# The gate's product as seven half-size products over pairs of chunks

### Which function is being tuned?

```python
# layer 0
x = x + attention(group_norm(x))        # 8 heads, T = 1024, with relative bias; then w_out
# layer 1
u = group_norm(x)                       # statistics per group of 32 channels
gate = sigmoid(einsum('bcnd,ed->bcne', u, W) + b)     # D = 1024, W is 1024 x 1024
gated = u * gate
x = x + where(abs(gated) < threshold, 0.0, gated)
```

### What does the change do?

Two chunks are taken together as a pair: the product of the 2x2 blocks of W (512x512 each) with the 2x2 blocks of U (512 inner rows by 512 columns) is made by seven products of blocks or of sums of blocks in place of eight. One product has 4 output tiles of 12 matmuls, so a pair has 28 units of 12 matmuls, and the kernel 56. Results of the products are summed in float32 in SBUF by VectorE (`read_bank`); products 1, 4, 5 and 6 of a pair yield output tiles. Sums of W's blocks are made on GpSimd during the heads, split into two float16 parts like the blocks themselves, and all seven operands are written to DRAM; four fit in SBUF, and the others are read back in a ring of four. Sums of U's blocks are made on VectorE and GpSimd. U's tiles are overwritten by the sums, so ScalarE normalises each output tile's U anew (`u_again`), and the final sum with x is made in place and stored from there. Heads of all operands of U are made on ScalarE and rests on GpSimd.

```diff
-W_HEADS = {(0, 3): 0} | {(h - 1, 5): h for h in range(1, 8)}
-W_RESTS = {(0, 7): 0, (7, 3): 7} | {(h, 0): h for h in range(1, 7)}
+W_HEADS = {(2 * i + q // 2, 3 + 2 * (q % 2)): (i, q) for i in range(4) for q in range(4) if (i, q) < (3, 2)}
+W_RESTS = {(2 * i + (q + 1) // 2, 0 if q % 2 else 6): (i, q) for i in range(4) for q in range(4) if (i, q) < (3, 2)}
+W_RESTS |= {(7, 1): (3, 2), (7, 2): (3, 3)}
 DVE_J = tuple(j for j in range(TB) if j not in POOL_J)
 ENGINES = 5
-YBUFS = 4
-UNITS = NCH * TB
-PIECES = UNITS + 1
+QB4 = TB // 2
+PRODUCTS = 7
+STEPS = PRODUCTS * QB4
+UNITS = NCH // 2 * STEPS
+OUT_PRODUCTS = (1, 4, 5, 6)
+PIECES = NCH * TB + 1
+RING = 4
+OBUFS = 3
...
+        w_scr = nc.dram_tensor("gate_operands", (PRODUCTS, 2, P, QB4, CH), F16, kind="Internal").ap()
...
-        w_in_stage = xT[:, 0:TB // 2, :].rearrange("p a (b e) -> p (a b) e", b=2)
+        w_in_stage = [xT[:, i, :].rearrange("p (k h e) -> p k h e", k=2, h=2) for i in range(QB4)]
+        w_sums = xT[:, QB4, :].rearrange("p (q e) -> p q e", q=4)
+        w_spill = xT[:, QB4 + 1, :].bitcast(F16)[:, 0:6 * CH].rearrange("p (m l e) -> p m l e", m=3, l=2)
+        WHs, WLs = (w[:, :, :].rearrange("p (s a) (b e) -> p s (a b) e", s=RING, b=2) for w in (WH, WL))
...
+        BH, BL = ([view(QB4 * CH // 2, F16).rearrange("p (i n) -> p i n", i=QB4) for _ in range(RING)] for _ in range(2))
+        U11, U21, U22, X = (view(QB4 * CH).rearrange("p (i n) -> p i n", i=QB4) for _ in range(4))
...
+        sum2 = [yT[:, t, :] for t in range(QB4)]
+        sum3 = [yT[:, QB4 + t, :] for t in range(QB4)]
+        gated = [xrT[:, s, :] for s in range(OBUFS)]
+        gate = [xrT[:, s, :] for s in (3, 6, 7)]
...
+        XO = [(0, k) for k in range(TB)] + [(1, k) for i in range(QB4) for k in (i, QB4 + i)]
+        XO += [(c + 2, k) for c, k in XO]
+
+        def outproj_at(p, s):
+
+            if p == 0 and 2 <= s < 2 + QB4:
+                return XO[TB + 2 * (s - 2):TB + 2 * (s - 2) + 2]
+            if p == 0 and 2 * QB4 <= s < 4 * QB4:
+                return XO[2 * s:2 * s + 2]
+            return []
+
+        def norms_at(p, s):
+
+            tasks = [(0, QB4 + s)] if p == 1 and s < QB4 else []
+            if 2 <= s < 2 + QB4:
+                tasks += [(1, s - 2)] + ([(1, QB4 + s - 2)] if p == 0 else [])
+            return [(p, c, k) for c, k in tasks]
+
+        def next_norms_at(p, s):
+
+            if p == 1:
+                return []
+            return [(1, 0, s - 11)] * (11 <= s < 11 + QB4) + [(1, 1, QB4 + s - 16)] * (16 <= s < 16 + QB4)
+
+        def heads_at(p, s):
+
+            tasks = [(7 * p + 1, s)] if p == 1 and s < QB4 else []
+            for m, at in ((2, 3), (3, 3 if p == 0 else 8), (4, 10), (5, 12), (6, 12)):
+                tasks += [(7 * p + m, s - at)] * (0 <= s - at < QB4)
+            tasks += [(7, s - 19)] * (p == 0 and 19 <= s < 19 + QB4)
+            return tasks
...
+            def store_w(i):
+
+                sp.wait_ge(w_lo, 4 * i + 4)
+                for l, w in enumerate((WHs, WLs)):
+                    sp.dma_start(w_scr[0:RING, l, :, i, :].rearrange("m p e -> p m e"), w[:, :, i, :]).then_inc(w_st, 16)
+                sp.dma_start(w_scr[RING:, :, :, i, :].rearrange("m l p e -> p (m l) e"),
+                             w_spill.rearrange("p m l e -> p (m l) e")).then_inc(w_st, 16)
...
+            for q in range(2 * PRODUCTS):
+                for t in range(QB4):
+                    if q:
+                        for n in pieces_of(QB4 * (q - 1) + t):
+                            store_y(n)
+                o = q + RING
+                if o < 2 * PRODUCTS:
+                    sp.wait_ge(mm_rdy, QB4 * (q + 1))
+                    for l, w in enumerate((WHs, WLs)):
+                        sp.dma_start(w[:, o % RING, :, :], w_scr[o % PRODUCTS, l]).then_inc(w_back[o % RING], 16)
...
+            def bank_free(p, m, t):
+
+                if m == 2:
+                    pe.wait_ge(gate_rdy, 16 * p + t + 1)
+                elif p or m:
+                    pe.wait_ge(bank_rd, reads_before(p, m, t) + 1 - QB4)
+                elif t >= 2:
+                    pe.wait_ge(os_lo, NCH)
+
+            def operand_ready(o, i):
+
+                pe.wait_ge(b_hi, HEADS.index((o, i)) + 1)
+                pe.wait_ge(b_lo, RESTS.index((o, i)) + 1)
+                if i == 0 and o >= RING:
+                    pe.wait_ge(w_back[o % RING], 32 * (o // RING))
+
+            def tile_product(o, i, t, a=0, z=CH, to=None):
+
+                s, m = o % RING, o % PRODUCTS
+                for l, (wp, bp) in enumerate(((WHs, BH), (WHs, BL), (WLs, BH))):
+                    mm = pe.matmul(bank(t if to is None else to)[:, a:z], wp[:, s, i, t * P:(t + 1) * P], bp[s][:, i, a:z],
+                                   start=(i == 0 and l == 0 and m not in (1, 5)), stop=(i == QB4 - 1 and l == 2),
+                                   skip_group_check=m in (1, 5))
+                return mm
+
+            for k in range(QB4):
                 outproj(0, k)
-
-
-            for n in range(PIECES):
-                cc, e, a, z = piece(n)
-                s = cc % 2
-                if n >= 4:
-                    pe.wait_ge(gate_rdy, n - 3)
-                elif n % 2 == 0:
-
-                    pe.wait_ge(os_lo, n + 2)
-                for k in range(TB):
-                    if k == TB // 2 and cc + 1 < NCH:
-                        outproj(cc + 1, e)
-                    if e == 0:
-                        wait_u_rest(pe, cc, k)
-                    for l, (wp, gp) in enumerate(((WH, GH), (WH, GL), (WL, GH))):
-                        mm = pe.matmul(bank(n % 4)[:, 0:z - a], wp[:, k, e * P:(e + 1) * P], gp[s][:, k, a:z],
-                                       start=(k == 0 and l == 0), stop=(k == TB - 1 and l == 2))
-                mm.then_inc(mm_rdy, 1)
+            pe.wait_ge(w_lo, 16)
+            for p in range(NCH // 2):
+                for m in range(PRODUCTS):
+                    o = PRODUCTS * p + m
+                    together = 2 if (p, m) in ((0, 0), (0, 2)) else 1
+                    for t0 in [0] + list(range(together, QB4)):
+                        tiles = range(t0, t0 + (together if t0 == 0 else 1))
+                        for t in tiles:
+                            for cc, k in outproj_at(p, QB4 * m + t):
+                                outproj(cc, k)
+                            bank_free(p, m, t)
+                        if (p, m, t0) == (1, PRODUCTS - 1, QB4 - 1):
+                            for half in range(2):
+                                for i in range(QB4):
+                                    mm = tile_product(o, i, t0, half * CH // 2, (half + 1) * CH // 2, (t0, 6)[half])
+                                mm.then_inc(mm_rdy, 1)
+                            continue
+                        for i in range(QB4):
+                            if t0 == 0:
+                                operand_ready(o, i)
+                            for t in tiles:
+                                mm = tile_product(o, i, t)
+                                if i == QB4 - 1:
+                                    mm.then_inc(mm_rdy, 1)
+                            if o == 0 and t0 == 0:
+                                outproj(0, QB4 + i)
...
+            def w_head(i, q):
+
+                if q == 0:
+                    act.wait_ge(w_ld[i], 32)
+                    to, src = WHs[:, 0:2, i, :], w_in_stage[i][:, :, 0, :]
+                elif q == 1:
+                    act.wait_ge(w_st, 48 * i)
+                    to, src = w_spill[:, 2, 0, :], w_in_stage[i][:, 1, 1, :]
+                elif q == 2:
+                    act.wait_ge(w_sum, 4 * i + 3)
+                    to, src = WHs[:, 2:4, i, :], w_sums[:, 0:2, :]
+                else:
+                    act.wait_ge(w_sum, 4 * i + 4)
+                    to, src = w_spill[:, 0:2, 0, :], w_sums[:, 2:4, :]
+                nc.scalar.activation(to, src, ACT.Copy, scale=W_UP).then_inc(w_hi, 1)
...
+            def normalise(p, c, k):
+
+                cc, i = 2 * p + c, k % QB4
...
+                nc.scalar.activation(norm_tile(c, k), xT[:, k, cc * CH:(cc + 1) * CH], ACT.Identity,
                                      bias=nmr[:, k:k + 1], scale=rstd[:, k:k + 1]).then_inc(u_rdy, 1)
...
+            def operand_head(o, i):
+
+                p, m = o // PRODUCTS, o % PRODUCTS
+                if o >= RING:
+                    act.wait_ge(mm_rdy, QB4 * (o - RING) + QB4)
+                if m < 2:
+                    k = QB4 * m + i
+                    nc.scalar.activation(BH[o % RING][:, i, :], xT[:, k, 2 * p * CH:(2 * p + 1) * CH], ACT.Identity,
+                                         bias=nmr[:, k:k + 1], scale=rstd[:, k:k + 1]).then_inc(b_hi, 1)
...
+                nc.scalar.activation(BH[o % RING][:, i, :], operand_tile(o, i), ACT.Copy).then_inc(b_hi, 1)
...
+            def u_again(n):
+
+                p, m, t, e, cc, a, z = piece(n)
+                if n >= OBUFS:
```

(203 more changed lines are left out.)

205 lines of the change are left out of this document (92 added, 113 removed).

### Where does the old version spend its time?

The page is one execution under the profiler, slowest core; times in us unless marked ns, Lnnn a source line. Parts: engine busy times, 40 slices in busy tenths (PEclk is TensorE's granted clock), DMA queues, the critical chain, the costliest instruction groups (busy, mean ns, idle before and its releaser), DMA issues.

```text
span 522.5 us, 9793 instructions; the slowest of 8 cores (503.2 to 522.5 us)
## 1 busy us (share of the span) xinstructions
PE 479.3 (92%) x3976; PEld 263.8 (50%) x3976; DVE 355.5 (68%) x534; ACT 311.4 (60%) x451; POOL 160.9 (31%) x128
## 2 busy tenths in 40 slices
PE   0799959889999999999999799779999999999996
PEld 0333444455656656565656478434444444444444
DVE  1588688888787868687989549896666544443224
ACT  2569768765867867677878684664343434333232
POOL 0000063342241515051424231034454544343212
PEclk9889978878888888889999899689999999999999
DMA  7999944001405032141211242013111111111111
GB/s 213 325 338 333 310 43 102 9 1 21 145 3 164 3 86 80 37 130 27 59 29 50 93 151 82 1 32 93 47 61 40 62 41 61 40 42 60 41 61 60
DMA packets 22844, 46.74 MB, mean 89 GB/s; under 512 B 8768, under 2 KB 11328, under 8 KB 21776
## 3 DMA queue, kind: packets, MB, share of 16 engines
q1 hardware_dynamic: 22800, 46.13, 28.6%
HBM read 34.93 MB, written 8.42 MB: 83 GB/s over the span
## 4 chain that ended last, share of the span: by engine, by line
PE 78%; DVE 13%; ACT 3%; DMA 3%; issue 2%; SPq 0%; DVEq 0%; ACTq 0%
PE ps L831 31%; PE ps L610 9%; PE ps L639 6%; PE ps L679 4%; PE ps L680 4%; PE ps L561 3%; PE ps L566 3%; PE ps L703 3%; PE ps L711 3%; PE ps L705 3%; PE ps L684 2%; DMA xT<-x 2%; DVE area L1243 2%; PE ps L643 2%; PE ps L534 2%
## 5 line engine op out<-in xcount | busy, mean ns | idle before, releaser
L831 PE MATMUL ps<-area,WH 128*128 128x512 f16 (+1 forms) x528 | 153.8, 374 | 0.2 <-DVE area L1364 0.2
L1027 POOL TENSOR_TENSOR area<-area 128x1024 f16<-128x1024 f32 x24 | 51.7, 2153 | 153.7 <-ACT area L952 153.7
L831 PE MATMUL ps<-area,WL 128*128 128x512 f16 (+1 forms) x264 | 98.7, 374 | 0.0
L1226 DVE TENSOR_REDUCE mxp<-ps 128x1 f32<-128x512 f32 x128 | 82.1, 682 | 14.2 <-PE ps L643 12.4
L952 ACT ACTIVATE area<-area 128x1024 f16<-128x1024 f32 x64 | 67.6, 1057 | 26.5 <-PE ps L711 24.9
L831 PEld LDWEIGHTS ps<-area,WH 128*128 128x128 f16 x528 | 51.7, 98 | 55.4 <-issue 1.6
L944 ACT ACTIVATE area<-ps 128x512 f32<-128x512 f32 x128 | 70.5, 589 | 13.1 <-PE ps L684 6.2
L1243 DVE TENSOR_TENSOR area<-area 128x1024 f16<-128x1024 f32 x40 | 53.7, 1343 | 18.5 <-ACT area L952 16.9
L1084 POOL TENSOR_TENSOR yT<-xrT,xT 128x512 f32<-128x512 f32 (+1 forms) x32 | 40.0, 1250 | 80.9 <-DVE xrT L1380 80.9
L1378 DVE TENSOR_TENSOR xrT<-area,yT 128x512 f32<-128x512 f32 (+1 forms) x33 | 34.2, 1035 | 39.8 <-ACT yT L1001 38.4
L679 PE MATMUL ps<-area 112*128 112x512 f16 x128 | 53.9, 421 | 3.4 <-DMA area<-max_row 3.3
(11 more groups left out here) (168 smaller groups left out, 765.8 us busy)
## 6 DMA issues: line engine op xcount, KB each, us to landing
xT<-x SPq DMA_DIRECT2D x16, 1024.0 KB, 15.3
xT<-x_own SPq DMA_DIRECT2D x8, 1024.0 KB, 7.7
out<-yT SPq DMA_DIRECT2D x31, 256.0 KB, 2.4
xT<-W SPq DMA_DIRECT2D x8, 512.0 KB, 5.0
WL<-w_qk SPq DMA_DIRECT2D x1, 1792.0 KB, 22.0
area<-bias_vectors SPq DMA_DIRECT2D x16, 96.0 KB, 3.1
area<-area SPq DMA_DIRECT2D x24, 64.0 KB, 2.1
area<-bias_vectors SPq DMA_DIRECT2D x16, 48.0 KB, 6.6
```

The costliest lines, as they stand in the source:

```text
L831: mm = pe.matmul(bank(n % 4)[:, 0:z - a], wp[:, k, e * P:(e + 1) * P], gp[s][:, k, a:z], start=(k == 0 and l == 0), stop=(k == TB - 1 and ...
L1027: nc.gpsimd.tensor_tensor(Plo[j % 2], P32[j % 2], Phi[j % 2], ALU.subtract).then_inc(lo_pool, 1)
L1226: nc.vector.tensor_reduce(mxp[:, i, half:half + 1], MB, AX.X, ALU.max).then_inc(m_free, 1)
```

### How long did it take before?

| what | value |
|---|---|
| time, median of 3 | 523.91 us (522.53 to 524.43) |
| profiled execution, its own time | 524.28 us |
| its span on core 5, the slowest | 522.5 us |
| TensorE matmul busy | 479.3 us, 92% of the span |
| VectorE busy | 355.5 us, 68% |
| ScalarE busy | 311.4 us, 60% |
| GpSimd busy | 160.9 us, 31% |
| gate product (line 831), matmuls | 528 with W's head, 264 with its rest |

### Faster or slower?

The edit cost 5.1% of the run time.

The changed kernel took 550.39 us (548.8 to 552.25, 6 runs) against 523.93 us for the kernel before in the same session: ratio 1.0507, 95% interval 1.0456 to 1.0557. The forecast was 519.5 us; the kernel became 5% slower. On some cores of an execution the granted clock stays at 0.81 in the heads, on others it is higher, up to 1.00, and the core that ends last and so sets the time is one at 0.81, before and after.

What follows compares the result with a forecast made beforehand. TensorE was taken to bound the kernel in the gate stage. From 523.9 us, less 20.3 for matmuls, plus 9 tail, 4 stall, 0 start and 3 heads, came 519.6 us; predicted 519.5 us, range 508 to 530.

Steps and rivals of the forecast that it cites:

- stalls: Start of the second pair in the gate: ScalarE reaches the second product's operands late, four banks absorbing most; 4 us added.
- the tail: After TensorE's last gate matmul: the queue grows about 0.6 us per unit over twelve units; 9 us added with half tiles.
- the heads: Stage before the gate: VectorE's larger rests of W, mostly hidden, add 3 us in the last head, where VectorE leads.
- TensorE's saving: Gate stage: 672 full matmuls replace 768, so 96 at 0.212 us, 20.3 us, leave the path.
- the start: Gate's start: about 3 us gained from needing four tiles of U, not eight, lost again to VectorE's sums and outputs; 0.
- The ring: Gate products 1, 4, 5, 6: multiply with U, absolute value, normalising anew, sigmoid take 3.15 us against a 2.54 us unit.
- The rival named in the forecast: Gate: ring costs 3.5 us per unit with hand-overs, stalls at pair starts double, giving 530 us; slower had chance 0.22.

### Why was the prediction wrong?

**The main cause.** The gate's products do get cheaper, as forecast, but TensorE then stands and waits for the engines around it. With all work behind the sigmoid left out (no second normalising, multiply, absolute value, threshold or sum with x) the changed kernel took 506.34 us in place of 550.39; with that work kept and only its order changed in three places it took 528.3 us, still 0.6% more than the kernel before in its session. In the changed kernel's trace TensorE has 21.6 us of gaps between its first and last gate matmul, 9.6 us more of matmul time than without that work, nearly all of it by the lowered clock, and a tail of 17.0 us in place of 5.1. The forecast's terms were 20.3 us off for the products, 4 on for stalls, 9 for the tail and 3 for the heads, -4.3 in all. The traces have 19.0 off, and 28.8, 11.9 and 2.8 on, +24.5 in all. The stalls are 24.8 of the 28.8 us between the two.

**TensorE's saving: right.** The forecast took off 96 matmuls at 0.212 us, 20.3 us; at the 0.216 us from start to start it would be 20.7. With the work behind the sigmoid left out, the way from the end of the heads to the last matmul was 19.0 us shorter than in the kernel before.

**The stalls: the step that failed.** For TensorE's waits in the gate stage the forecast had "the four banks absorb most of it ... 4 us of stall", for ScalarE's late operands of the second pair's second product, and 0 net for the start. Measured against the run without the work behind the sigmoid, which has the same matmuls, the stage is 28.9 us longer (186.0 against 157.1): 19.3 us more gaps (21.6 against 2.3) and 9.6 us more of matmul time (164.4 against 154.8 us). The stall that the forecast named is there, in the place and of the size that it gave: 4.1 us in three gaps at the start of the second pair. What it had at nothing is the rest. In the first pair, TensorE waited 8.7 us for a 0.7 us sum of VectorE that stood in VectorE's queue behind two sums of U's blocks and the multiply and threshold of two output tiles; moving the output-projection steps of this place two units later took the gap to 0.6 us, let one of 3.8 us appear behind it, and brought 5.3 us. In the second pair's fourth product 5.9 us came from GpSimd: I had no term for that engine, although its instructions went from 128 to 188 and its busy time from 160.9 to 249.5 us. Having the operand's head and rest made two steps earlier brought only 1.6 us, no more than the shift between sessions, with GpSimd still busy 10.20 of 11 us there.

**The clock had no term either.** A gap was priced by its own length. The 8.7 us gap is followed by 6 us at granted clock 0.51, 1.2 GHz; the windows with the gaps around 450 and 480 us have mean clocks of 0.76 and 0.61. Of the 9.6 us of added matmul time 8.6 follow from the granted clock (10.3 us lost to it in the stage against 1.7 without the work behind the sigmoid). The 9.6 us are a third of the stage's loss.

**The ring and the tail: right in mechanism, 3 us short.** The ring is the closed chain of multiply, absolute value, normalising anew and sigmoid, and back to the next unit's multiply. The forecast was 3.15 us per unit and 9 us on the tail; the trace shows 3.33 us and 11.9 us. The term that was mis-sized is the multiply, 1.26 us in the ring and not 1.03; 0.1 us of hand-overs was left out, and normalising and sigmoid took 0.17 us less than forecast. Normalising anew ahead of the absolute value, the same instructions in another order, took the round to 2.28 us, the tail to 7.4 us and the kernel from 550.39 to 536.37 us. This is the largest gain of any single change of order.

**The heads: the number right, half of its reason missing.** Forecast 3 us, measured 2.8 us on the core at clock 0.81. The forecast counted VectorE's larger rests of W alone. Leaving out GpSimd's 16 sums of W's blocks, with VectorE's rests kept, took back about half of the delay on such cores (heads ending at 331.2 us on average against 333.0, and 329.3 in the kernel before), so the agreement is partly luck. On a core not held at 0.81 the heads end 17.7 us later (core 0, 310.7 against 328.4 us); it costs nothing only because slower cores end last.

**The rival named in the forecast** had 3.5 us per round and doubled stalls, 530 us. It had the right sign, and again too little for the stalls: the first pair's gap, GpSimd and the clock behind the gaps are not in it.

What the runs leave open: with the order changed in all three places the stage is still 171.2 us against 157.1. GpSimd is nearly full at 469 to 474 us; that taking work from it would give those microseconds back was not tried.

### What carries over to other kernels?

When a change shortens the unit of the engine that bounds a kernel, redo the sum for every other engine against the new unit: the busy time per unit, and the length of each closed ring of dependences across engines. Here a ring of 3.33 us stood against a unit of 2.59 us. Then walk each in-order queue at the places where two kinds of work meet, because here a 0.7 us instruction behind about 8 us of unrelated ones cost TensorE 8.7 us plus the slow clock behind the gap. Before calling such a change worthless, reorder: three edits that changed no instruction gave back 22 of the 26 us, though here that was not enough to make the change pay.

### What did the runs show of the hardware?

The time of a VectorE operation with two inputs in SBUF depends on whether GpSimd is at work: the 128x512 float32 multiply takes 0.68 us when it starts with GpSimd idle and 1.25 us when it starts at 530.37 us inside a GpSimd sum that runs from 529.81 to 531.07 us; the sums of U's blocks reach 1.64 us. VectorE operations on 128x512 that read one input from PSUM hold 0.67 to 0.69 us throughout. GpSimd suffers as well: its sum with x takes 1.26 us when it starts ahead of VectorE's operation and up to 1.7 us otherwise. The Trainium skill's page "SBUF — State Buffer", section "SBUF: two separate sides", describes a port pair that the two engines hold in turns for a whole instruction. The trace agrees: the multiply above ends 0.56 us after the GpSimd sum does, nearly the 0.68 us that it takes alone. With ScalarE's normalising moved by one place, most multiplies of the last units start with GpSimd idle and take 0.68 us. That is the likely reason that the round fell to 2.28 us and not to the 2.7 us that was expected; the GpSimd sum that starts behind such a multiply takes 1.66 us there.

TensorE's gaps of 1.5 and 2.1 us at 451 and 454 us of the changed kernel, with 0.8 us of matmuls between them, go with a lower clock too: it stands at 1.00 up to 454 us and at 0.50 from there to 461 us, though each gap is far shorter than the one of 8.7 us.

VectorE's rests of W of 1,024 columns that are written to the halves of two operands take 1878 ns on average in the changed kernel, in place of 1217. With GpSimd's sums of W's blocks left out they take 1451 ns, seven of the eight 1.21 or 1.22 us. So it is GpSimd's work beside them and not where they are written: the longest in both kernels, 3.1 us, start within 0.1 us behind the start of a GpSimd rest of 2.1 us.
